# Gate inputs of a chunked recurrence: fp16 value and fp16 rest in place of one f32 value

**Profiler page.** The page is one execution under the profiler, slowest core; times in us unless marked ns, Lnnn a source line. Parts: engine busy times, 40 slices in busy tenths (PEclk is TensorE's granted clock), DMA queues, the critical chain, the costliest instruction groups (busy, mean ns, idle before and its releaser), DMA issues.

```text
span 1598.5 us, 38781 instructions
## 1 busy us (share of the span) xinstructions
PE 1425.4 (89%) x13438; PEld 1032.1 (65%) x13438; DVE 893.9 (56%) x3041; ACT 573.1 (36%) x2036; POOL 158.3 (10%) x359
## 2 busy tenths in 40 slices
PE   5888866666799999999998999999999999999997
PEld 2465334433344444444456699999999999999995
DVE  5576888888463322241243366666655555555555
ACT  2343377777200110020004744444433333333331
POOL 0030166666100000000000000000000000000000
PEclk9889999999999999999999955555565666656665
DMA  3100000000000000000001000000000000000001
GB/s 106 40 1 1 14 0 0 0 0 0 1 1 1 7 7 0 0 1 0 0 0 40 1 0 0 0 1 0 0 1 2 0 0 0 0 1 0 0 0 66
DMA packets 12727, 11.63 MB, mean 7 GB/s; under 512 B 2148, under 2 KB 12420, under 8 KB 12676
## 3 DMA queue, kind: packets, MB, share of 16 engines
q1 hardware_dynamic: 12676, 10.97, 2.2%
HBM read 8.41 MB, written 2.56 MB: 7 GB/s over the span
## 4 chain that ended last, share of the span: by engine, by line
PE 63%; DVE 14%; POOL 8%; issue 7%; ACT 6%; POOLq 3%; DMA 0%; DVEq 0%; ACTq 0%
PE bank L1376 16%; PE bank L1320 15%; PE bank L1388 12%; PE bank L1141 9%; POOL work L453 4%; DVE Yp L1069 3%; PE bank L1364 3%; PE bank L1340 3%; ACT Yp L651 2%; POOL work L449 2%; POOLq L444 2%; ACT Yp L642 2%; PE bank L1264 1%; PE bank L1218 1%; DVE Yp L1075 1%
## 5 line engine op out<-in xcount | busy, mean ns | idle before, releaser
L1376 PE MATMUL bank<-AT,ident 128*128 (+1 forms) x1878 | 437.4, 399 | 1.2 <-DVE AT L1049 1.2
L1376 PEld LDWEIGHTS bank<-AT,ident 128*128 128x128 f32 x1878 | 387.8, 300 | 1.7 <-DVE AT L1049 1.7
L1388 PE MATMUL bank<-Yp,rz 128*128 128x32 f16 x5952 | 296.2, 189 | 26.1 <-DVE Yp L1075 19.0
L1388 PEld LDWEIGHTS bank<-Yp,rz 128*128 128x128 f16 x5952 | 278.9, 107 | 44.8 <-DVE Yp L1075 29.7
L1320 PE MATMUL bank<-AT,Yp 128*128 (+1 forms) x1200 | 261.5, 379 | 7.5 <-issue 3.6
L1320 PEld LDWEIGHTS bank<-AT,Yp 128*128 (+1 forms) x1200 | 117.1, 98 | 153.6 <-issue 15.6
L1069 DVE TENSOR_TENSOR_SCAN Yp<-Yp 128x128 f32<-128x128 f32 x312 | 132.6, 425 | 142.9 <-ACT Yp L645 133.1
L642 ACT ACTIVATE Yp<-bank 128x64 f32<-128x64 f32 x312 | 71.4, 229 | 313.7 <-PE bank L1388 313.7
L1388 PE MATMUL bank<-Yp,Wd 128*128 128x32 f16 x2208 | 175.4, 186 | 0.0
L1388 PEld LDWEIGHTS bank<-Yp,Wd 128*128 128x128 f16 x2208 | 150.2, 105 | 0.0
L921 DVE TENSOR_SCALAR rz<-iota_u,work 128x640 f16<-128x640 f16 x480 | 148.8, 380 | 0.0
(11 more groups left out here) (194 smaller groups left out, 1541.4 us busy)
## 6 DMA issues: line engine op xcount, KB each, us to landing
out<-X SPq DMA_DIRECT2D x4, 512.0 KB
X<-in_x SPq DMA_DIRECT2D x3, 640.0 KB, 6.0
Wcat<-in_L_gnn_Wf SPq DMA_DIRECT2D x4, 256.0 KB, 3.1
AT<-in_L_mix_Wqkv SPq DMA_DIRECT2D x1, 768.0 KB, 8.4
Wcat<-in_L_gnn_W SPq DMA_DIRECT2D x3, 256.0 KB, 2.8
Wd<-in_L_gnn_W SPq DMA_DIRECT2D x3, 256.0 KB, 4.2
X<-in_x SPq DMA_DIRECT2D x1, 512.0 KB, 8.4
out<-X SPq DMA_DIRECT2D x1, 384.0 KB
```

Of the source, the lines that this page charges most:

```text
L1376: nc.tensor.matmul(ps[2 * g + u % 2][:, 0:GW], ident[:, :], row[:, g * GW:(g + 1) * GW], start=True, stop=False, skip_group_check=True)
L1388: ins = nc.tensor.matmul(bank[:, o:o + CH], w[:, k, col(b)], h[:, u % 2, k * CH:(k + 1) * CH], start=False, stop=last and k == KH - 1, ski ...
```

**Timings so far.**

| what | us |
|---|---|
| median of 3 runs (1599.15 to 1600.81) | 1599.44 |
| span of the profiled execution | 1598.5 |
| gate stage, about 850 to 914 | 64, granted clock 0.95 |
| 128 coarse steps, about 914 to 1149.5 | 235.5, granted clock 0.51 |
| 184 full steps, about 1149.5 to 1577 | 427.5, granted clock 0.62 |
| identity matmuls L1376, 6 records in a step (x1878) | 437.4 busy, 399 ns each |
| normalizing one tile, L1033 (x20) | 0.41 each |
| VectorE's three-operand step over 512 columns of a bank, L1005 | 0.746 each |
| cast of V and its rest, L1038 and L1040 | 0.95 and 1.76 |

**Task.**

```python
xi, xg, xo = xt @ U_i + b_i, xt @ U_c + b_c, xt @ U_o + b_o   # the gates' input part
def step(carry, xs):
    h, c = carry
    i_t = sigmoid(xi_t + h @ V_i)
    g_t = tanh(xg_t + h @ V_c)
    o_t = sigmoid(xo_t + h @ V_o)
    c_new = h * c + i_t * g_t
    h_new = o_t * tanh(c_new)
    return (h_new, c_new), h_new
```

**Patch.**

`xg` keeps its bytes, and is read as two fp16 parts: the value rounded (q = 0, written by ScalarE) and what rounding lost (q = 1, made by VectorE, which reads the bank a second time). Its order is now part, block, chunk, step, with 81 places for a chunk. A bank is given free by VectorE instead of ScalarE. VectorE's normalizing of tiles, which ran ahead, now goes between the groups' rests, and so do the preparations of the recurrence (memsets, the split of V). The memset of the whole `hist` becomes two small ones. `preload` takes six fp16 matmuls of 64 columns instead of three f32 ones, with a column every 81 elements.

```diff
+        ident_h = sb("ident_h", [P, P], FP16)
...
-        xg = at32[:, 0:(L + 1) * 3 * GW].rearrange("p (t n) -> p t n", t=L + 1)
+        xg = at32[:, 0:o1].bitcast(FP16).rearrange("p (q b c t) -> p q b c t", q=2, b=3 * KH, c=CH)
...
+        def gate_columns(s, b, q):
+            return xg[:, q, b, TC * s:TC * s + TC, 0:L]
...
-                    dest = xg[:, 0:L, b * CH + TC * s:b * CH + TC * s + TC].rearrange("p t c -> p c t")
-                    nc.scalar.activation(dest, ps[n % 4][:, 0:TW].rearrange("p (c t) -> p c t", c=TC),
+                    nc.scalar.activation(gate_columns(s, b, 0), ps[n % 4][:, 0:TW].rearrange("p (c t) -> p c t", c=TC),
...
-            for t in range(NT):
+            def normalized(t):
                 if t >= 2:
                     dve.wait_ge(S["xt2_done"], t - 1)
                 nc.vector.tensor_scalar(xn2[:, t % 2], X[:, t, :], stat[:, t, 0:1], rstd[:, t:t + 1],
                                         ALU.subtract, ALU.mult).then_inc(S["xn2_ready"], 1)
...
-            nc.vector.memset(hist, 0.0).then_inc(S["st_init"], 1)
...
-            nc.vector.tensor_copy(xg[:, L, :], xg[:, 0, :]).then_inc(S["g_wrap"], 1)
+            def gate_rests(s):
+                for b in range(3 * KH):
+                    n = s * 3 * KH + b
+                    dve.wait_ge(S["g_stored"], n + 1)
+                    nc.vector.scalar_tensor_tensor(
+                        out=gate_columns(s, b, 1), in0=ps[n % 4][:, 0:TW].rearrange("p (c t) -> p c t", c=TC),
+                        scalar=gcol[:, b // KH, b % KH:b % KH + 1], in1=gate_columns(s, b, 0),
+                        op0=ALU.add, op1=ALU.subtract).then_inc(S["g_rest"], 1)
+                if s == 3:
+                    nc.vector.memset(warm[:, :], 0.0).then_inc(S["warm_done"], 1)
...
+                if s == 4:
+                    nc.vector.memset(before[:, :, :, SKIP], 0.0).then_inc(S["st_init"], 1)
+                    nc.vector.memset(hist[:, :, 0:1], 0.0).then_inc(S["st_init"], 1)
+                    dve.wait_ge(S["v_loaded"], 48)
+                    nc.vector.tensor_copy(Vhi, Vraw).then_inc(S["v_hi"], 1)
+                if s == 5:
+                    dve.wait_ge(S["v_hi"], 1)
+                    nc.vector.tensor_tensor(Vlo, Vraw, Vhi, ALU.subtract).then_inc(S["v_lo"], 1)
+
+            gate_input_order(normalized, gate_rests)
+            dve.wait_ge(S["g_rest"], (NP // TW) * 3 * KH)
+            for q in range(2):
+                nc.vector.tensor_copy(xg[:, q, :, :, L], xg[:, q, :, :, 0]).then_inc(S["g_wrap"], 1)
...
-                        pe.wait_ge(S["g_stored"], n - 3)
+                        pe.wait_ge(S["g_rest"], n - 3)
...
-                row = xg[:, ds(t, 1), :].rearrange("p t n -> p (t n)")
                 for g in range(3):
-                    nc.tensor.matmul(ps[2 * g + u % 2][:, 0:GW], ident[:, :], row[:, g * GW:(g + 1) * GW],
-                                     start=True, stop=False, skip_group_check=True)
+                    for q in range(2):
+                        part = xg[:, q, g * KH:(g + 1) * KH, :, ds(t, 1)].rearrange("p b c t -> p b (c t)")
+                        nc.tensor.matmul(ps[2 * g + u % 2][:, 0:GW].rearrange("p (b c) -> p b c", b=KH),
+                                         ident_h[:, :], part,
+                                         start=q == 0, stop=False, skip_group_check=True)
```

More of the change, by code:

```diff
@@ L203, in graph_layer_kernel @@
         fields2 = wd32[:, EB * P:2 * EB * P].rearrange("p (b e) -> p b e", b=EB)
-        xg = at32[:, 0:(L + 1) * 3 * GW].rearrange("p (t n) -> p t n", t=L + 1)
         o1 = (L + 1) * 3 * GW
+        xg = at32[:, 0:o1].bitcast(FP16).rearrange("p (q b c t) -> p q b c t", q=2, b=3 * KH, c=CH)
         hist = at32[:, o1:o1 + KH * (CH * L + 1)].rearrange("p (k n) -> p k n", k=KH)
         assert o1 + KH * (CH * L + 1) <= NT * ND // 2
+        before = hist[:, :, 0:CH * L].rearrange("p k (c t) -> p k c t", t=L)
+        behind = hist[:, :, 1:CH * L + 1].rearrange("p k (c t) -> p k c t", t=L)
         Ucat = Wcat[:, :, :, :].rearrange("p a k n -> p (a k n)")[:, 0:KH * 3 * D] \
@@ L248, in graph_layer_kernel @@
         std2_done rstd2_done x2_bn x2_stat xn2_ready xt2_done xt2_copied
-        u_loaded v_loaded gb_loaded g_done g_stored g_wrap v_hi v_lo st_init
+        u_loaded v_loaded gb_loaded g_done g_stored g_rest g_wrap ident_done v_hi v_lo st_init
         cg_done ci_done co_done gg_done gi_done go_done hc_done c_done tc_done hhi_done h_f32
@@ L663, in _ @@
             nc.vector.memset(v1[:, :, :, P:P + 1], 1.0).then_inc(S["v_ones"], 1)
+            dve.wait_ge(S["iota_ready"], 3)
+            nc.vector.tensor_copy(ident_h[:, :], ident[:, :]).then_inc(S["ident_done"], 1)
             def norm_stats(data, ready, done, stats):
@@ L1034, in _ @@
                                         ALU.subtract, ALU.mult).then_inc(S["xn2_ready"], 1)
[L1037 to L1043, removed]
@@ L1044, in _ @@
-            nc.vector.memset(h0, 0.0).then_inc(S["st_init"], 1)
-            nc.vector.memset(hist, 0.0).then_inc(S["st_init"], 1)
-            nc.vector.memset(h_hi, 0.0).then_inc(S["hhi_done"], 1)
-            nc.vector.memset(h_lo, 0.0).then_inc(S["hlo_done"], 1)
-            dve.wait_ge(S["g_stored"], (NP // TW) * 3 * KH)
-            nc.vector.tensor_copy(xg[:, L, :], xg[:, 0, :]).then_inc(S["g_wrap"], 1)
-            dve.wait_ge(S["st_init"], 4)
+            def gate_rests(s):
[8 more added lines that the diff above has]
+                    nc.vector.memset(warm[:, :], 0.0).then_inc(S["warm_done"], 1)
+                    nc.vector.memset(st[:, 15 * GW:23 * GW], 0.0).then_inc(S["st_init"], 1)
+                    nc.vector.memset(cell0, 0.0).then_inc(S["st_init"], 1)
+                    nc.vector.memset(h0, 0.0).then_inc(S["st_init"], 1)
+                    nc.vector.memset(h_hi, 0.0).then_inc(S["hhi_done"], 1)
+                    nc.vector.memset(h_lo, 0.0).then_inc(S["hlo_done"], 1)
+                if s == 4:
[6 more added lines that the diff above has]
+                    nc.vector.tensor_tensor(Vlo, Vraw, Vhi, ALU.subtract).then_inc(S["v_lo"], 1)
@@ L1052, in kc @@
+            gate_input_order(normalized, gate_rests)
+            dve.wait_ge(S["g_rest"], (NP // TW) * 3 * KH)
+            for q in range(2):
+                nc.vector.tensor_copy(xg[:, q, :, :, L], xg[:, q, :, :, 0]).then_inc(S["g_wrap"], 1)
+            dve.wait_ge(S["st_init"], 5)
             def kc(ap):
                 return ap.rearrange("p (k c) -> p k c", k=KH)
-            before = hist[:, :, 0:CH * L].rearrange("p k (c t) -> p k c t", t=L)
-            behind = hist[:, :, 1:CH * L + 1].rearrange("p k (c t) -> p k c t", t=L)
@@ L1368, in _ @@
             gate_input_order(transpose, gate_products)
-            pe.wait_ge(S["g_wrap"], 1)
+            pe.wait_ge(S["g_wrap"], 2)
             pe.wait_ge(S["v_lo"], 1)
+            pe.wait_ge(S["ident_done"], 1)
             def preload(u, t):
-                row = xg[:, ds(t, 1), :].rearrange("p t n -> p (t n)")
                 for g in range(3):
-                    nc.tensor.matmul(ps[2 * g + u % 2][:, 0:GW], ident[:, :], row[:, g * GW:(g + 1) * GW],
-                                     start=True, stop=False, skip_group_check=True)
+                    for q in range(2):
[3 more added lines that the diff above has]
+                                         start=q == 0, stop=False, skip_group_check=True)
             def steps(r, first, end, full):
```

**Estimate beforehand.** It took TensorE and the loop through h as nearly level, so a shorter preload pays until the loop alone sets the step: 1599 - 10 - 21 + 16 = 1584 us, with 1571 to 1602 for eight times in ten.

**After the run.** New time over old: 1.1294, so slower.

| what | before | after |
|---|---|---|
| median, us | 1600.12 (1599.15 to 1601.02) | 1807.2 (1804.25 to 1809.46) |
| ratio, 95% interval | | 1.1294 (1.1278 to 1.131) |
| span of the profiled execution, us | 1598.5 | 1802.7 |
| scans L1069 / L1091, one in each step | 312 | 392 |
| gate stage, first normalized tile to first scan, us | 65.8 | 82.5 |

A forecast was written before the change was run, and what follows sets the result against it.

The forecast's parts named there:

- 184 full steps: Recurrence: the number of full steps over which the prediction summed its gain, giving back about 21 us.
- about 10 us go: Coarse steps: sixteen loops with seven steps each plus a loop turn; with all at 1.73 us, about 10 us saved.
- give back about 21 us: Full steps: 0.16 us of 2.32 is preload still running; at 2.18 us, some already there, 184 steps save about 21 us.
- 1.03: Full step: predicted us from the new h's beginning to tanh, from 0.60 plus sixteen more matmuls at 27 ns between starts.
- 11 us: Gate stage: each of six groups' transposes waits about 1.9 us for last store, its rest and tiles, 11 us added.
- some 4: Gate stage: the preparations put between, 0.95, 1.76 and about 1 us, add some 4 us.
- 1: Gate stage: the last rest and second copy add 1 us.
- 0.81, 0.5 and two tiles of 0.41: Gate stage, per-group wait: last store 0.81 us, its rest about 0.5, two or three tiles at 0.41; put at about 1.9.
- The way to slower: Preload: slow column reads make it 1.28 us, steps gain nothing, gate stage's 16 us leave 1615 us; chance of slower 0.16.
- columns 81 elements apart may be read slowly: Preload matmuls: strided columns might take four times 27 ns per 32 columns, making the preload 1.28 us.
- the 0.053 of the forecast: Preload: forecast pace in us of one fp16 matmul of 64 columns; six come to 0.32 us.

**Why the prediction was wrong.**

**The step that failed.** The prediction took 1599 us, 10 off for the coarse steps, 21 off for "184 full steps" and 16 on for the gate stage: 1584 us. It summed over 312 steps as if their number were a constant of the program. It is not: rounds of 80 steps go on until the chunks' ends move by no more than a bound of 2^-15, a test on computed values. The change alters these values in their last digits, and the test after 312 steps, met before, was missed. The main cause of the measured 207 us is this extra round: 80 full steps, 180.8 us from the first test to the second in the trace of the changed kernel, and 35.8 us for the loop's turns that do nothing, less the 12.4 us by which it was ahead at the first test. With the test's bound raised by a quarter and nothing else altered, the changed kernel took 312 steps and 1587.02 us; with the bound doubled 1589.98 us, 0.994 of the kernel before (0.9923 to 0.9956).

**Where the extra round comes from.** The kernel before, with its gates' input rounded to an fp16 value and rest, and then kept in f32 in the old layout with the old preload, also took 392 steps, and 1861.01 us. So the stored values are enough, and neither the stride of 81 nor the fp16 matmuls nor the smaller memset is needed for it. The test lay near its bound on both sides: the kernel before already needs the round, and 1819.93 us, when its bound is halved, and the changed one is freed of it by a quarter more. It isn't that small rests vanish in fp16: stored 2048 times as large, they left 392 steps and 1813.58 us. Why just this rounding moves the ends more is not settled; multiplying the f32 values by 1 + 2^-22 left 312 steps and 1605.97 us, 8.16 us of it the pass itself, which neither shows nor excludes that other changes of the last digits can bring the round.

**The terms of the sum, at equal steps.** Up to the first test the stages moved by -12.8, -13.1 and +16.7 us, where -10, -21 and +16 were put. So without the round the sum would have been some 6 us too low.

**The coarse steps, "about 10 us go".** Right: 240.4 us became 227.6. The seven steps of each loop turn that the forecast counted gave 11.1 us of it, as they now run at the loop's own 1.73 us; the steps with the loop's turn, which it left out, gave the other 1.8.

**The full steps, "give back about 21 us".** The mechanism was right, the size too large: 13.1 us. The forecast was a fall from 2.32 to 2.18 us, with some steps there already; 21 us are 150 such falls. In the trace of before only 123 steps took about 2.32 us, and 58 already took 2.18 to 2.24; the latter come with a higher granted clock, 0.69 in a stretch of eight steps with four of them and 0.50 in one with none. After, nearly all take 2.21 us at a clock of 0.50, since tanh follows the new h after 1.08 us and not 1.03. So 123 steps gained 0.11 us each.

**The gate stage, "11 us", "some 4" and "1".** The sum was right, 65.8 us became 82.5, 16.7 us more against the 16 forecast, but partly by luck. TensorE does wait for the tiles, which now stand behind the rests on VectorE. A group without preparations has it wait 1.53 us, though, not 1.9 (and the forecast's own terms, 0.81, 0.5 and two tiles of 0.41, come to 2.1): the store of a block fell to 0.53 us, and only the first tile is waited for. Preparations included, TensorE's idle time around the groups' transposes rose by 10.8 us, from 2.3 to 13.1, against the 15 forecast; the last rest and second copy cost 1.0 as forecast. The other 5 us are longer work of TensorE, which the forecast did not have: the products of the last two groups took 14.78 us instead of 13.09, after an idle time of 3.20 us and with a granted clock of 0.66 from 912 to 916 us.

**The way to slower, "columns 81 elements apart may be read slowly".** This was to make the six matmuls of the preload four times as long, 1.28 us. They follow each other about 0.12 us apart (0.89 us for six records, the last of 0.30, so 0.59 for five), between the 0.053 of the forecast and the 0.21 of this case. That costs nothing here: behind them TensorE still waits for the new h, 0.29 us in the full step shown and 0.23 in a coarse one. The way the time really went, by the number of rounds, was among none of the prediction's cases.

**What to carry to other kernels.**

Before summing durations, ask which counts depend on the data: where a loop ends by a test on values, a change that alters their last digits can alter the number of turns, and one turn can outweigh all that the instructions save (here 217 us against 9). Compare the counts of a once-per-step instruction in the two traces first, and then the times for equal counts. A test that is met narrowly is a cost that waits; it is worth knowing by how much a bound is met before changing what feeds it.

**What the runs showed of the hardware that was not expected.**

A matmul of 64 fp16 columns lying 162 bytes apart followed the last after about 0.12 us at half clock, against some 27 ns for 32 contiguous columns. The Trainium skill (SBUF — State Buffer, Door 1: The DMA port swizzle, the note on cachelines) says that an access that crosses to a new 16-byte line pays a penalty; the trace agrees, as every column here is in another line, though no run took the same six matmuls with contiguous columns.

ScalarE's store of a block fell from 0.81 us to 0.53 when it wrote fp16 along the steps instead of f32 with 192 elements between; no run parted the type from the stride.

A turn of a loop in which every engine only reads a flag and skips its body cost about 1.2 us, as an estimate from 35.8 us for 29 turns with the entering of the loop in it.

In the gate stage of after, TensorE's granted clock was 0.70 on the mean from 899 to 902.5 us and 0.66 from 912 to 916, soon after idle times of 2.48 and 3.20 us; between and behind these stretches it was 1.00 (902.5 to 909.5, 916 to 926). Before, with no idle time over 0.77 us between the groups, it was 1.00 from 886 to 914.
